# Softmax exponentials of the second sequence head by head on ScalarE, with new buffers and orders, in a decoder layer on eight cores

## The chip, the cores and the metric

One Trainium2 chip, all 8 cores. Each core computes two of the sixteen sequences by itself; the cores don't talk to each other. The metric is the device time of the slowest core in microseconds, as a median of several executions. A core has five engines with queues of their own, which meet only by semaphores: TensorE (PE in the profile, its weight loads PEld), VectorE (DVE), ScalarE (ACT), GpSimd (POOL) and SyncE (SP), which here starts the DMAs.

## The reference, cut to what matters

```python
# x: 16 x 256 x 256, ctx: 16 x 77 x 256, all float32
a = softmax(x @ x.T, axis=1) @ x                 # self-attention without weights, per sequence
x1 = layernorm(x + a)
Q, K, V = heads(x1 @ w_q.T), heads(ctx @ w_k.T), heads(ctx @ w_v.T)   # 16 heads of 16
s = where(mask, -1e9, Q @ K.T / 4)               # per head 256 x 77
att = softmax(s, axis=-1) @ V
x2 = layernorm(x1 + (att @ w_o.T + b_o))
light = gelu(rms_norm(x2) * g_l @ w1_l + b1_l) @ w2_l + b2_l          # hidden 128
heavy = gelu(rms_norm(x2) * g_h @ w1_h + b1_h) @ w2_h + b2_h          # hidden 1024; every row is routed
out = layernorm(x2 + light + heavy)
```

## The kernel before, in words

A core holds 512 rows: two sequences, each two tiles of 128 rows, numbered t = 0 to 3; tiles 0 and 1 are the first sequence, 2 and 3 the second. Weights, inputs and all intermediate results stay in SBUF; the only stores are the four result tiles. There are three stages, A (self-attention and its layer norm), B (attention over the 77 context rows, its projection and the second norm), and C (feed-forward with 9 blocks of 128 hidden columns for each sequence, n = 0 to 17, and the last norm). The feed-forward weights and activations are split into a rounded high part and a low rest (w1_h and w1_l, xn_h and xn_l, hid_h and hid_l), and each product is three matmuls.

There is no planner in the code. Each engine's queue is a list of calls written out by hand at the end of its function (POOL from L382, ACT from L549, DVE from L840, PE from L1192), and each call waits on semaphores for its data and counts up one of its own. The PE list also has explicit waits between calls. An engine takes its list strictly in order, so a call that waits holds up all that stand behind it.

Stage B for a tile t and a half gr of its heads (8 heads of 77 keys, 616 columns, in rows of 80) goes like this. PE: turn_x1, query, score. ACT or DVE copy between them (copy_x1t, high_q). DVE: mask_scores (L725, writes probs in SBUF) and row_maxima (L731). POOL: shift (L351) subtracts each head's maximum from its 77 columns in place. ACT: exponentials (L474), one Exp over 128x616. PE: turn_probs (L1087) turns the probabilities in four fills k = 0 to 3, ACT or DVE copies them back (copy_pt, L482 and L805), and PE multiplies with the values (attend). For tiles 0 and 1 the row sums come out of that product and DVE divides afterwards (inverse_sums, normalise); then PE turns the result (turn_att). For tiles 2 and 3 DVE sums first (sums L735, invert L739), POOL scales the probabilities (scale, L358), and attend_turned (L1117) gives the result already turned. Then high_att (a copy), project_out (L1135), b_residual, statistics, moments, args, floor_variance (DVE), power (POOL, L340, one over the root for both norms), rms_norm (DVE), b_norm (ACT), turn_xn (PE, L1142), high_xn (ACT) and low_xn (DVE).

Stage C: up (L1158, 6 matmuls), gelu (ACT, L534, in PSUM), high_hidden (ACT L546 or DVE L827), low_hidden (DVE L785), down (L1167, 6 matmuls). The hidden blocks lie in a ring of 4 slots, so block n waits for down(n - 4). Of the weights, w1 is scaled by the norm's gamma (scale_w1), split high (high_w1 on ACT) and low (low_w1 on POOL, L374), and w2 split alike (high_w2, low_w2 L379). POOL's list mixes the shifts and scales with these low parts, add_bo (L346), add_b2 (L369) and the powers.

x1T, qT, pT and attT have two buffers, used by t % 2, so a copy for tile t waits until tile t - 2 has been read. Tuples at the head of the file (L68 to L99) say which PSUM bank each result goes to and which engine does a copy (0 is ACT, 1 DVE, 2 POOL).

## Time and profile before

| What | us |
|---|---|
| runs (median; lowest, highest) | 77.42; 77.26, 77.94 |
| the profiled execution, its own time | 77.14 |
| its span, first to last instruction, slowest core | 75.4 (cores 74.6 to 75.4) |
| PE busy in the span | 67.1 (89%) |
| DVE, POOL, ACT busy | 53.7, 42.5, 40.7 |
| mean granted TensorE clock, by core | 0.983 to 1.000 |

The time of a run is the device time of the slowest core; the span lies inside it, so 1.7 us of the 77.14 lie around the span. A busy PE means that some matmul is in its pipeline: two matmuls overlap, and the step from one start to the next is shorter than the length that is shown for one. In a timeline row of several instructions the time goes from the first start to the last end.

### The profile page before, as it was taken

What the parts mean: (1) busy time and instruction counts of PE and PEld (TensorE: products, weight loads), DVE (VectorE), ACT (ScalarE), POOL (GpSimd) and SP (SyncE); (2) the same over time, 40 slices, a digit from 0 to 9 for tenths busy, and PEclk for the clock granted to TensorE, in tenths of its full rate; (3) what the DMA queues carried; (4) which work ended last, traced back from release to release, by engine and by line L of the source; (5) the groups of instructions that cost most, each with busy time, mean ns of one, the idle gap of its engine ahead of it and who ended that gap; (6) DMA issues with size and microseconds to landing.
All of it is one profiled execution on the core that took longest, in us unless ns stands there. A gap on an engine that the chain in (4) does not pass through costs nothing.

```text
span 75.4 us, 1639 instructions; the slowest of 8 cores (74.6 to 75.4 us)
## 1 busy us (share of the span) xinstructions
PE 67.1 (89%) x568; PEld 58.8 (78%) x568; DVE 53.7 (71%) x149; ACT 40.7 (54%) x91; POOL 42.5 (56%) x63
## 2 busy tenths in 40 slices
PE   5992999999999999998899999999999999999400
PEld 2370788889989898895677799899999999999300
DVE  0025366989999999999988811988886993185960
ACT  5205195029949983984573699666261976420000
POOL 6700001533999999999999999991570050000230
PEclk9999999999999999999999999999999999999999
DMA  0899889999710000000000000000000004000013
GB/s 4 268 150 210 269 224 329 330 304 291 284 48 4 0 0 9 0 0 4 0 0 0 4 9 0 0 0 0 0 0 9 0 0 139 0 0 0 0 40 103
DMA packets 3432, 5.72 MB, mean 76 GB/s; under 512 B 736, under 2 KB 1376, under 8 KB 3424
## 3 DMA queue, kind: packets, MB, share of 16 engines
q1 hardware_dynamic: 3424, 5.62, 25.9%
q8 instruction: 4, 0.07, 0.4%
q14 instruction: 4, 0.03, 0.2%
HBM read 5.09 MB, written 0.52 MB: 74 GB/s over the span
## 4 chain that ended last, share of the span: by engine, by line
PE 45%; POOL 21%; DMA 12%; SPq 8%; issue 5%; DVE 3%; ACT 2%; POOLq 1%; ACTq 0%
PE psum L1158 17%; PE psum L1167 16%; DMA w_f<-w_first 12%; POOL probs L351 10%; POOL w_l L374 4%; PE psum L1135 4%; PE psum L1087 3%; PE psum L1117 3%; POOL w_l L379 2%; POOL x_bo L346 2%; POOL probs L358 2%; PE psum L1142 1%; SPq L293 1%; ACT w_h L512 1%; SPq L296 1%
## 5 line engine op out<-in xcount | busy, mean ns | idle before, releaser
L340 POOL TENSOR_TENSOR rstd<-var_in,neg_half 128x1 f32<-128x1 f32 (+1 forms) x12 | 7.2, 610 | 27.0 <-DVE var_in L673 26.8
L1158 PE MATMUL psum<-xn_h,w_h 128*128 128x256 f32 x36 | 10.4, 288 | 0.1
L1167 PE MATMUL psum<-w_h,hid_h 128*128 128x256 f32 x36 | 10.3, 285 | 0.1
L1167 PE MATMUL psum<-w_l,hid_h 128*128 128x256 f32 x36 | 10.2, 283 | 0.0
L1167 PE MATMUL psum<-w_h,hid_l 128*128 128x256 f32 x36 | 10.2, 282 | 0.0
L1158 PE MATMUL psum<-xn_h,w_l 128*128 128x256 f32 x36 | 10.1, 281 | 0.0
L1158 PE MATMUL psum<-xn_l,w_h 128*128 128x256 f32 x36 | 10.1, 281 | 0.0
L534 ACT ACTIVATE psum<-psum,small_c 128x256 f32<-128x256 f32 x18 | 7.7, 449 | 4.0 <-PE psum L1158 3.8
L351 POOL TENSOR_TENSOR probs<-probs,row_max 128x616 f32<-128x616 f32 x8 | 9.7, 1234 | 0.0
L827 DVE CAST hid_h<-psum 128x256 fp32r<-128x256 f32 x10 | 4.1, 415 | 5.9 <-ACT psum L534 3.2
L785 DVE TENSOR_TENSOR hid_l<-psum,hid_h 128x256 fp32r<-128x256 f32 x18 | 7.3, 420 | 1.1 <-ACT hid_h L546 0.9
L1167 PEld LDWEIGHTS psum<-w_h,hid_h 128*128 128x128 f32 x36 | 6.8, 190 | 0.3 <-issue 0.3
L1158 PEld LDWEIGHTS psum<-xn_h,w_h 128*128 128x128 f32 x36 | 6.8, 189 | 0.3 <-issue 0.3
L482 ACT ACTIVATE pT<-psum 128x384 f32<-128x384 f32 (+1 forms) x14 | 5.2, 448 | 3.4 <-PE psum L1087 3.4
L1158 PEld LDWEIGHTS psum<-xn_l,w_h 128*128 128x128 f32 x36 | 6.8, 188 | 0.0
L1158 PEld LDWEIGHTS psum<-xn_h,w_l 128*128 128x128 f32 x36 | 6.8, 188 | 0.0
L1167 PEld LDWEIGHTS psum<-w_l,hid_h 128*128 128x128 f32 x36 | 6.8, 188 | 0.0
L1167 PEld LDWEIGHTS psum<-w_h,hid_l 128*128 128x128 f32 x36 | 6.8, 188 | 0.0
L379 POOL TENSOR_TENSOR w_l<-w_f,w_h 128x256 fp32r<-128x256 f32 x9 | 6.7, 758 | 0.0
L374 POOL TENSOR_TENSOR w_l<-w_f,w_h 128x640 fp32r<-128x640 f32 (+1 forms) x4 | 5.6, 1418 | 1.2 <-ACT w_h L512 1.2
L474 ACT ACTIVATE probs<-probs 128x616 f32<-128x616 f32 x8 | 5.9, 732 | 0.8 <-POOL probs L351 0.8
L725 DVE TENSOR_TENSOR probs<-psum,limit 128x616 f32<-128x616 f32 x8 | 6.1, 789 | 0.2 <-PE psum L1072 0.2
(96 smaller groups left out, 161.9 us busy)
## 6 DMA issues: line engine op xcount, KB each, us to landing
w_f<-w SPq DMA_DIRECT2D x3, 384.0 KB, 10.2
wT<-w_att SPq DMA_DIRECT2D x4, 256.0 KB, 7.7
w_f<-w_first SPq DMA_DIRECT2D x1, 640.0 KB, 8.7
xT<-x_t SPq DMA_DIRECT2D x2, 256.0 KB, 4.5
xs<-x_tok SPq DMA_DIRECT2D x2, 256.0 KB, 5.2
w_f<-w_last SPq DMA_DIRECT2D x1, 512.0 KB, 9.7
out<-resid SPq DMA_DIRECT2D x4, 128.0 KB, 1.7
rows_b<-rows SPq DMA_DIRECT2D x1, 384.0 KB, 10.6
```

The lines of the kernel that those rows point to most:

```text
L340: g.tensor_tensor(rstd[:, stage, t, 0:n], var_in[:, stage, t, 0:n], neg_half[:, 0:n], ALU.pow).then_inc(rstd_ready[stage], 1)
L351: g.tensor_tensor(part, part, row_max[:, t, gr * GH:(gr + 1) * GH].unsqueeze(2).to_broadcast([P, GH, KEYS]), ALU.subtract).then_inc(shifte ...
L374: g.tensor_tensor(w1_l[:, d, cols], w1_f[:, d, cols], w1_h[:, d, cols].bitcast(F32), ALU.subtract).then_inc(w1_low, 1)
L379: g.tensor_tensor(w2_l[:, f], w2_f[:, f], w2_h[:, f].bitcast(F32), ALU.subtract).then_inc(w2_low[2], 1)
L474: s_.activation(part, part, ACT.Exp).then_inc(exped, 1)
L482: s_.activation(pT[:, t % 2, chunks.start:chunks.stop], bank(TURN_BANKS[n], len(chunks), P), ACT.Copy).then_inc(pt_copied[0], 1)
L534: s_.activation(hidden(n), hidden(n), ACT.Gelu, bias=small_c[:, f:f + 1]).then_inc(gelu_done, 1)
L725: v.tensor_tensor(of_blocks(t, gr), scores_of(t, gr).rearrange("p a (h k) -> p a h k", k=KEYS), limit[:, t].unsqueeze(1).unsqueeze(1).to_b ...
L785: v.tensor_tensor(hid_l[:, s], hidden(n), hid_h[:, s].bitcast(F32), ALU.subtract).then_inc(hid_low, 1)
L827: v.tensor_copy(hid_h[:, s], hidden(n)).then_inc(hid_high[1], 1)
L1158: e = t_.matmul(psum[:, UP_BANKS[n], 0:SEQ], w[:, d, cols], xp[:, b, d], start=(d == 0 and w is w1_h and xp is xn_h), stop=(d == DT - 1 an ...
L1167: e = t_.matmul(down_out(TOK * b + j), h[:, s, j * P:(j + 1) * P], w[:, f], start=(f == 0 and (b > 0 or j == 0) and h is hid_h and w is w2_h),
```

## The change

For the second sequence's four groups (tiles 2 and 3, both halves) POOL no longer shifts the scores. row_maxima writes the negated maximum, and exponentials does 8 ACTIVATEs of 128x77, one a head, with that maximum as bias, a pointer to one value for each partition. x1T, qT, pT and attT get a buffer for each tile, and the waits that guarded the two buffers go. The ring of hidden blocks gets 6 slots. pack_v moves from ACT to POOL. floor_variance counts up a semaphore of its own. The home tuples, the PSUM banks and all four lists are new; where a helper has no calls left on an engine (copy_x1t and high_att on DVE) it goes. The diff, cut: of the lists only the parts that matter for what follows; the STATS constant in it is 6 as before.

```diff
-RING = 4
+RING = 6
...
-X1T_HOMES = (1, 1, 1, 0)
-HIGH_Q_HOMES = (1, 0, 0, 0)
-PT_HOMES = (0, 0, 0, 0, 0, 0, 0, 0, 0, 0, 0, 0, 0, 0, 1, 1)
-HIGH_ATT_HOMES = (0, 0, 1, 0)
-HID_HIGH_HOMES = (1, 1, 1, 1, 0, 0, 0, 1, 1, 0, 0, 1, 0, 0, 1, 1, 0, 1)
-SHIFT_HOMES = (2, 2, 2, 2, 2, 2, 2, 2)
-A_SCALE_HOMES = (1, 0, 0, 0)
-W1_SCALE_HOMES = (1, 0, 1, 0, 1, 0)
+X1T_HOMES = (0, 0, 0, 0)
+HIGH_Q_HOMES = (0, 1, 0, 0)
+PT_HOMES = (0, 0, 0, 0, 0, 0, 0, 0, 0, 0, 0, 0, 0, 1, 0, 0)
+HIGH_ATT_HOMES = (0, 0, 0, 0)
+HID_HIGH_HOMES = (0, 0, 0, 0, 1, 1, 0, 1, 1, 0, 1, 0, 0, 0, 1, 1, 1, 0)
+SHIFT_HOMES = (2, 2, 2, 2, -1, -1, -1, -1)
+A_SCALE_HOMES = (1, 0, 1, 0)
+W1_SCALE_HOMES = (0, 0, 1, 1, 1, 1)
 BO_HOMES = (2, 2, 2, 2)
 W2_LOW_HOMES = (2, 2, 2, 2, 2, 2, 2, 2, 2)
 SCALE_HOMES = (2, 2, 2, 2)
-PACK_HOME = 0
+PACK_HOME = 2
 
 FIRST_TURNED = 2
 
+BY_HEAD = (False, False, False, False, True, True, True, True)
...
-        x1T = sb("x1T", [P, 2, DT, P])
-        qT = sb("qT", [P, 2, GROUPS, P])
+        x1T = sb("x1T", [P, TILES, DT, P])
+        qT = sb("qT", [P, TILES, GROUPS, P])
...
-                pool.wait_ge(var_ready[stage], n * (t + 1))
+                pool.wait_ge(var_ready[stage], t + 1)
+                if stage == B:
+                    pool.wait_ge(floor_ready, t + 1)
...
+            def pack_v():
+                pool.wait_ge(vbd_ready, len(SPREAD_CHUNKS))
+                g.tensor_copy(v_packed[:, :, :].rearrange("p c (s w) -> p c s w", w=DK), vbd[:, :, SEQS - 1, :, 0:DK]
+                              ).then_inc(v_packed_set[2], 1)
...
             shift(0, 0)
+            shift(0, 1)
             low_w2(0)
-            shift(0, 1)
-            low_w2(1)
-            join_b2()
             shift(1, 0)
             shift(1, 1)
+            low_w2(1)
             add_bo(0)
             add_bo(1)
-            shift(2, 0)
-            shift(2, 1)
-            shift(3, 0)
+            add_bo(2)
+            add_bo(3)
+            join_b2()
+            pack_v()
             scale(2, 0)
-            shift(3, 1)
             scale(2, 1)
+            low_w2(2)
             scale(3, 0)
             scale(3, 1)
             power(B, 0)
             power(B, 1)
-            low_w2(2)
             low_w2(3)
-            add_b2(0)
-            add_b2(1)
             low_w2(4)
             low_w2(5)
             low_w1(2)
             low_w1(3)
+            power(B, 2)
+            power(B, 3)
             low_w2(6)
             low_w2(7)
             low_w2(8)
-            add_bo(2)
-            add_bo(3)
-            power(B, 2)
-            power(B, 3)
+            add_b2(0)
+            add_b2(1)
             add_b2(2)
             add_b2(3)
             power(C, 0)
...
             def copy_x1t(t):
                 act.wait_ge(x1_turned, t + 1)
-                if t >= 2:
-                    act.wait_ge(q_ready, t - 1)
-                s_.activation(x1T[:, t % 2], bank(X1T_BANKS[t], DT, P), ACT.Copy).then_inc(x1t_copied[0], 1)
+                s_.activation(x1T[:, t], bank(X1T_BANKS[t], DT, P), ACT.Copy).then_inc(x1t_copied[0], 1)
...
             def exponentials(t, gr):
+                if BY_HEAD[GROUPS * t + gr]:
+                    act.wait_ge(maxed, GROUPS * t + gr + 1)
+                    for h in range(gr * GH, (gr + 1) * GH):
+                        part = probs[:, t, h * STRIDE:h * STRIDE + KEYS]
+                        e = s_.activation(part, part, ACT.Exp, bias=row_max[:, t, h:h + 1])
+                    e.then_inc(exped, 1)
+                    return
                 act.wait_ge(*after(shifted, SHIFT_HOMES, GROUPS * t + gr))
                 part = of_heads(t, gr)
                 s_.activation(part, part, ACT.Exp).then_inc(exped, 1)
...
             exponentials(0, 0)
             high_q(2)
-            pack_v()
             exponentials(0, 1)
             high_q(3)
             copy_pt(0, 0)
             copy_pt(0, 1)
+            exponentials(1, 0)
             copy_pt(0, 2)
+            exponentials(1, 1)
             copy_pt(0, 3)
-            exponentials(1, 0)
-            exponentials(1, 1)
+            exponentials(2, 0)
             copy_pt(1, 0)
             copy_pt(1, 1)
+            exponentials(2, 1)
             copy_pt(1, 2)
-            exponentials(2, 0)
+            copy_pt(1, 3)
             high_att(0)
-            copy_pt(1, 3)
-            exponentials(2, 1)
             exponentials(3, 0)
+            exponentials(3, 1)
+            high_att(1)
             copy_pt(2, 0)
             copy_pt(2, 1)
-            high_att(1)
-            exponentials(3, 1)
             copy_pt(2, 2)
             copy_pt(2, 3)
             copy_pt(3, 0)
-            copy_pt(3, 1)
+            copy_pt(3, 2)
+            copy_pt(3, 3)
             b_norm(0)
+            high_att(2)
             b_norm(1)
+            high_att(3)
             high_xn(0, 0)
             high_xn(0, 1)
-            high_att(3)
-            scale_w1(5)
             high_w1(2)
             high_w1(3)
             gelu(0)
+            high_hidden(0)
             gelu(1)
+            high_hidden(1)
             gelu(2)
+            high_hidden(2)
             gelu(3)
-            gelu(4)
-            high_hidden(4)
-            gelu(5)
-            gelu(6)
-            gelu(7)
-            gelu(8)
-            high_hidden(5)
-            high_hidden(6)
+            high_hidden(3)
             b_norm(2)
             b_norm(3)
             high_xn(1, 0)
             high_xn(1, 1)
...
             def row_maxima(t, gr):
                 dve.wait_ge(masked, GROUPS * BIASED[:t].count(False) + gr + 1)
-                v.tensor_reduce(row_max[:, t, gr * GH:(gr + 1) * GH], of_heads(t, gr), AX_X, ALU.max).then_inc(maxed, 1)
+                v.tensor_reduce(row_max[:, t, gr * GH:(gr + 1) * GH], of_heads(t, gr), AX_X, ALU.max,
+                                negate=BY_HEAD[GROUPS * t + gr]).then_inc(maxed, 1)
 
             def sums(t, gr):
                 dve.wait_ge(exped, GROUPS * t + gr + 1)
...
             row_maxima(2, 1)
             mask_scores(3, 0)
+            mask_scores(3, 1)
+            sums(2, 0)
             inverse_sums(0)
             normalise(0)
+            invert(2, 0)
             row_maxima(3, 0)
-            mask_scores(3, 1)
-            sums(2, 0)
-            invert(2, 0)
-            row_maxima(3, 1)
             sums(2, 1)
             invert(2, 1)
+            row_maxima(3, 1)
             inverse_sums(1)
             normalise(1)
-            b_residual(0)
             sums(3, 0)
             invert(3, 0)
-            statistics(B, 0)
             sums(3, 1)
             invert(3, 1)
+            b_residual(0)
+            statistics(B, 0)
             moments(B, 0)
+            b_residual(1)
+            args(B, 0)
             floor_variance(0)
-            args(B, 0)
-            b_residual(1)
             statistics(B, 1)
             moments(B, 1)
             floor_variance(1)
             args(B, 1)
-            high_att(2)
+            copy_pt(3, 1)
             rms_norm(0)
             rms_norm(1)
-            copy_pt(3, 2)
-            copy_pt(3, 3)
+            scale_w1(4)
+            scale_w1(5)
             low_xn(0, 0)
             low_xn(0, 1)
-            scale_w1(4)
-            high_hidden(0)
+            b_residual(2)
+            statistics(B, 2)
+            moments(B, 2)
+            args(B, 2)
+            b_residual(3)
+            statistics(B, 3)
+            moments(B, 3)
+            args(B, 3)
+            floor_variance(2)
+            floor_variance(3)
             low_hidden(0)
-            high_hidden(1)
-            high_hidden(2)
             low_hidden(1)
             low_hidden(2)
-            high_hidden(3)
+            rms_norm(2)
+            rms_norm(3)
             low_hidden(3)
-            low_hidden(4)
-            b_residual(2)
-            statistics(B, 2)
...
             attend(0, 0)
+            pe.wait_ge(vbd_ready, 3)
+            turn_probs(0, 3)
             attend(0, 1)
-            attend(0, 2)
             pe.wait_ge(masked, 6)
             score(3)
-            attend(0, 3)
             pe.wait_ge(pt_copied[0], 2)
             turn_probs(1, 0)
             pe.wait_ge(pt_copied[0], 3)
             turn_probs(1, 1)
+            attend(0, 2)
+            attend(0, 3)
             pe.wait_ge(pt_copied[0], 4)
             turn_probs(1, 2)
             pe.wait_ge(pt_copied[0], 5)
             turn_probs(1, 3)
-            pe.wait_ge(att_ready, 1)
+            pe.wait_ge(masked, 8)
+            attend(1, 0)
             turn_att(0)
-            pe.wait_ge(pt_copied[0], 6)
-            attend(1, 0)
             attend(1, 1)
-            pe.wait_ge(pt_copied[0], 7)
-            project_out(0)
             attend(1, 2)
             attend(1, 3)
-            pe.wait_ge(masked, 8)
+            project_out(0)
             turn_probs(2, 0)
+            pe.wait_ge(pt_copied[0], 6)
+            turn_att(1)
+            pe.wait_ge(att_ready, 1)
             turn_probs(2, 1)
-            turn_att(1)
-            attend(2, 0)
+            pe.wait_ge(pt_copied[0], 7)
+            turn_probs(2, 2)
+            pe.wait_ge(pt_copied[0], 8)
+            turn_probs(2, 3)
             pe.wait_ge(att_high[0], 1)
             project_out(1)
-            pe.wait_ge(pt_copied[0], 8)
-            turn_probs(2, 2)
             pe.wait_ge(att_ready, 2)
-            turn_probs(2, 3)
+            attend(2, 0)
+            pe.wait_ge(att_high[0], 2)
+            turn_probs(3, 0)
             pe.wait_ge(pt_copied[0], 9)
-            turn_probs(3, 0)
+            turn_probs(3, 1)
             pe.wait_ge(pt_copied[0], 10)
-            turn_probs(3, 1)
-            attend(2, 1)
-            pe.wait_ge(att_high[0], 2)
             turn_probs(3, 2)
             pe.wait_ge(pt_copied[0], 11)
             turn_probs(3, 3)
+            attend(2, 1)
             pe.wait_ge(pt_copied[0], 12)
-            project_out(2)
+            attend(3, 0)
+            attend(3, 1)
             pe.wait_ge(pt_copied[0], 13)
             turn_xn(0, 0)
+            pe.wait_ge(pt_copied[1], 1)
+            turn_xn(0, 1)
             pe.wait_ge(pt_copied[0], 14)
-            turn_xn(0, 1)
-            pe.wait_ge(att_high[1], 1)
-            attend(3, 0)
-            attend(3, 1)
+            project_out(2)
+            pe.wait_ge(pt_copied[0], 15)
+            project_out(3)
             pe.wait_ge(x2_ready, 1)
             up(0)
-            pe.wait_ge(pt_copied[1], 1)
+            pe.wait_ge(att_high[0], 3)
             up(1)
             pe.wait_ge(x2_ready, 2)
-            project_out(3)
-            pe.wait_ge(pt_copied[1], 2)
             up(2)
+            pe.wait_ge(att_high[0], 4)
+            up(3)
             pe.wait_ge(xn_low, 1)
-            up(3)
-            pe.wait_ge(xn_low, 2)
-            up(4)
-            pe.wait_ge(att_high[0], 3)
             down(0)
-            pe.wait_ge(hid_low, 1)
-            up(5)
-            pe.wait_ge(hid_low, 2)
-            up(6)
-            pe.wait_ge(hid_low, 3)
-            up(7)
-            pe.wait_ge(hid_low, 4)
-            up(8)
             down(1)
             down(2)
+            pe.wait_ge(xn_low, 2)
+            turn_xn(1, 0)
             down(3)
+            pe.wait_ge(hid_low, 1)
+            turn_xn(1, 1)
...
```

## Rows read from the trace of the kernel before

**Rows 1.** Busy time by stage: from:to, length, busy us (xinstructions) of each engine, clock, DMA

```profile
24.60:34.70 10.10, 9.82 (x101) 8.84 (x99) 9.81 (x18) 7.78 (x17) 10.10 (x12) 1.00 0.01 2
34.70:43.00 8.30, 7.76 (x98) 5.75 (x98) 7.46 (x24) 4.69 (x12) 8.30 (x10) 1.00 0.00 0
...
48.00:69.60 21.60, 21.60 (x183) 21.60 (x183) 15.83 (x50) 10.47 (x26) 6.89 (x11) 1.00 0.04 13
```

**Rows 2.** Chain that ended last, in order of time: start us, us, what

```profile
7.68 8.70 DMA w_f<-w_first
...
18.55 3.07 POOL w_l L374 x2
...
27.20 1.24 POOL probs L351
...
29.82 3.55 POOL probs L351 x3
...
43.04 1.66 PE psum L1158 x12
44.70 0.86 PE psum L1135 x4
...
64.91 4.69 PE psum L1167 x39
```

**Rows 3.** Groups by line, ACT, shapes apart: count, busy us, mean ns, idle before

```profile
L474 ACT ACTIVATE probs<-probs 128x616 f32<-128x616 f32 x8 | 5.9, 732 | 0.8 <-POOL probs L351 0.8
...
L505 ACT ACTIVATE w_f<-w_f,small_c 128x512 f32<-128x512 f32 x3 | 2.1, 710 | 0.0
...
L498 ACT ACTIVATE x_scaled<-xs,inv_sum 128x256 f32<-128x256 f32 x3 | 1.5, 500 | 0.0
...
L439 ACT ACTIVATION_READ_ACCUMULATOR attn<-psum,neg_max 128x1 f32 x4 | 0.8, 192 | 0.0
```

**Rows 4.** Timeline of ACT: start us, us, instruction [idle before, releaser]

```profile
23.56 0.72 ACT L474 ACTIVATE probs<-probs 128x616 f32<-128x616 f32 x1
24.18 0.37 ACT L469 ACTIVATE qT<-psum 128x256 f32<-128x256 f32 x1
...
25.94 1.43 ACT L482 ACTIVATE pT<-psum 128x384 f32<-128x384 f32 x4
...
31.20 0.74 ACT L474 ACTIVATE probs<-probs 128x616 f32<-128x616 f32 x1
...
45.08 1.28 ACT L534 ACT_TABLE_LOAD   x1
46.37 1.91 ACT L534 ACTIVATE psum<-psum,small_c 128x256 f32<-128x256 f32 x5
```

**Rows 5.** Groups by line, POOL, shapes apart

```profile
L379 POOL TENSOR_TENSOR w_l<-w_f,w_h 128x256 fp32r<-128x256 f32 x9 | 6.7, 758 | 0.0
...
L335 POOL COPY vbd<-slot_mask 128x80 f32<-128x80 f32 x1 | 0.3, 323 | 0.0
```

**Rows 6.** Timeline of PE, output projection and attends of the second sequence

```profile
36.68 1.13 PE L1135 MATMUL psum<-wT,attT 128*128 128x256 f32 x4
...
41.88 1.08 PE L1117 MATMUL psum<-pT,v_packed 128*32 128x128 f32 x32
```

**Rows 7.** Timeline of DVE, 36.9 to 43.7 us

```profile
36.93 0.79 DVE L735 TENSOR_REDUCE exp_total<-probs 128x8 f32<-128x616 f32 x1
...
38.17 0.42 DVE L756 TENSOR_TENSOR psum<-psum,x_bo 128x256 f32<-128x256 f32 x1
...
39.39 0.14 DVE L673 TENSOR_SCALAR var_in<-mean_var 128x1 f32<-128x1 f32 x1
...
40.13 1.05 DVE L684 TENSOR_SCALAR xn<-psum,mean_var,rstd 128x256 f32<-128x256 f32 x2
...
42.19 0.76 DVE L772 TENSOR_TENSOR xn_l<-psum,xn_h 128x256 fp32r<-128x256 f32 x2 [0.21 <-ACT xn_h L528]
42.86 0.80 DVE L767 TENSOR_SCALAR w_f<-w_f,small_c 128x512 f32<-128x512 f32 x1
```

More of the change, by code:

```diff
@@ L489, in high_att @@
                     act.wait_ge(att_turned, t + 1)
-                if t >= 2:
-                    act.wait_ge(projected, t - 1)
-                s_.activation(attT[:, t % 2], bank(ATT_BANKS[t], GROUPS, P), ACT.Copy).then_inc(att_high[0], 1)
+                s_.activation(attT[:, t], bank(ATT_BANKS[t], GROUPS, P), ACT.Copy).then_inc(att_high[0], 1)
             def a_scale(t):
@@ L618, in _ @@
             high_xn(1, 1)
+            gelu(4)
+            gelu(5)
+            gelu(6)
+            high_hidden(6)
+            gelu(7)
+            gelu(8)
             gelu(9)
@@ L621, in _ @@
             gelu(10)
-            high_hidden(10)
             gelu(11)
+            high_hidden(11)
             gelu(12)
@@ L631, in _ @@
             gelu(17)
-            high_hidden(16)
+            high_hidden(17)
         @block.vector
@@ L975, in _ @@
             low_hidden(15)
+            high_hidden(16)
             low_hidden(16)
-            high_hidden(17)
             low_hidden(17)
@@ L1099, in attend @@
                     heads, first = CHUNK_HEADS[c], WINDOW[c]
-                    e = t_.matmul(psum[:, PV_BANKS[t], heads.start * VW:heads.stop * VW], pT[:, t % 2, c],
+                    e = t_.matmul(psum[:, PV_BANKS[t], heads.start * VW:heads.stop * VW], pT[:, t, c],
                                   vbd[:, c, t // TOK, heads.start - first:heads.stop - first].rearrange("p h c -> p (h c)"),
```

238 lines of the change are left out of this document (107 added, 131 removed).

## Prediction

> **What bounds the kernel now.** I read the busy time by stage first. From 24.6 to 43.0 us, the attention over the context, GpSimd (POOL) is busy in every microsecond, and TensorE (PE) in 17.58 of 18.4; from 48.0 to 69.6 us, the feed-forward part, PE has no gap at all [rows 1]. So the end is set by when the feed-forward part starts and by what PE must issue after it; ScalarE (ACT), 7.78 of 10.1 us busy and then 4.69 of 8.3, is the engine with room. Next the chain that ended last: the load of w1 lands at 16.38 us, two weight corrections on POOL end at 21.62, then come the shifts of the scores on POOL, and from 43 us PE [rows 2]. That is the chain that the change cuts: the four shifts of the second sequence, 1.24 us each, go from POOL to ACT. The reader is to see that a chain through POOL is removed, and that the same work comes back on ACT at another price.
>
> **The price of one exponential by head.** Before, eight heads are one ACTIVATE of 128x616, 0.73 us, and the next one starts 0.62 us after it, so 0.10 us overlap [rows 3, 4]. After, they are eight ACTIVATEs of 128x77 with a per-partition pointer. No row has that shape. The nearest are the two with a pointer from SBUF to SBUF: 0.500 us at 256 columns and 0.710 at 512, so 0.82 ns a column and, 179 columns below 256, 0.353 us for one at 77 [rows 3]. Less the overlap of 0.10, one starts 0.25 us after the other: 2.0 us a group in place of 0.62, and 5.5 us more on ACT for four groups. Bounds: below, 0.077 us (the wide form's price per column, no fixed cost), 0.62 us a group; above, 0.353 us, no overlap, 2.8 us a group. I take 0.25, as its rows are nearest in operands and memory.
>
> Two rules of the Trainium skill pull apart here. "ScalarE: Activation LUTs", section "What happens when an exp ACTIVATE runs" (Step-by-step), has scale and bias done in the same instruction at no charge of their own; by that rule a group would stay near its 0.62 us, which is rival 1 below. The same page, section "What ACT_TABLE_LOAD costs", gives an ACTIVATE with a pointer bias a fixed 280 ns and an overlap of about 93 ns, an estimate of 0.25 us between two of 77 columns; the 0.500 us row at 256 columns agrees with it.
>
> **The walk, part by part.** Times are of the profiled execution; a handover between engines costs about 0.07 us in these rows, and a copy can begin about 0.2 us after the last matmul of its group is issued.
>
> Start to 28.2 us. The new orders ahead of the scores gain little: PE is nearly gapless there, and w1 still lands at 16.38 us. POOL's first correction starts at about 18.8 us (18.55 before; two take 3.05), then four shifts of the first sequence at 1.18 us from start to start and one low_w2 at 0.7, without the second low_w2 and join_b2 that stood between them [rows 2, 5]: the last ends at 27.3 instead of 28.4. ACT does exponentials(1, 1) (0.62) and copy_pt(0, 3) (0.26) and begins exponentials(2, 0) at 28.2, where before it began at 31.2 [rows 4].
>
> 28.2 to 38.1 us. From here ACT does not wait. In its new order: exponentials(2, 0) 2.0 to 30.2; two copies, 0.37 and 0.26 (four in a row took 1.43 [rows 4]), to 30.8; exponentials(2, 1) to 32.8; two copies and high_att(0), 0.89, to 33.7; exponentials(3, 0) and (3, 1) to 37.7; then high_att(1), done at 38.1. Behind those instructions wait: on PE, turn_probs(1, 3) and attend(1, 0) for the copy at 30.7, attend(1, 2) for the one at 33.3 and project_out(1) for high_att(1); on VectorE (DVE), sums(2, 0) for the first group and, behind it in the same queue, the normalise(0) that PE's turn_att(0) needs. By the issue lengths of PE's groups this leaves PE idle about 0.9, 0.2, 0.9 and 1.5 us. project_out(1) is issued at 38.1 where it was at 36.7 [rows 6].
>
> 38.1 us to the feed-forward part. DVE ends sums(3, 1) and invert(3, 1), 0.95 us after the last exponential ends at 37.8, at 38.8; then, in the new order, b_residual(0), statistics and moments of tile 0 (1.1), b_residual(1), args and floor of tile 0, and statistics to args of tile 1 (1.4), to 41.25, and copy_pt(3, 1) to 41.65 [rows 7]. PE's attend(3, 0) stands behind that copy: 41.7, two attends at 0.58 (32 matmuls from 41.88 to up(0) at 43.04), two turn_xn 0.44, then project_out(2) and (3), 0.86 each, both now ahead of up(0) [rows 2, 6]. That gives up(0) at 45.0. DVE's own path ends there too: power(B, 1) on POOL is done at about 41.9, rms_norm(1) at 42.7 (two take 1.05), two scale_w1 at 0.78 to 44.3, two low_xn 0.76 to 45.0 [rows 7]. Before, up(0) was at 43.04, with project_out(3), 0.86, still to come [rows 2].
>
> Feed-forward part. Before, 43.04 to 69.60, where tile 2's last matmul ends, is 26.56; less that project_out(3), 25.7 [rows 2]. Before, PE lost about 0.5 us there ahead of the first down, as the table load (1.28) and the first gelu were late [rows 4]. After, I count 0.05 to 0.07 ahead of each of the first three downs, as gelu and high_hidden now alternate on ACT at 0.75 a pair against 0.71 for a down, and 0.3 to 0.4 at turn_xn(1, 0) and down(3), which wait for power(B, 2) and (B, 3) behind low_w1 on POOL: about 0.1 more than before in all. So the same matmul ends at 45.05 + 25.7 + 0.1 = 70.85, against 69.60, and the list behind it is unchanged. Sum: 1.25 us later.
>
> Priced at nothing. Six ring slots and one buffer per tile take away waits for down, pv_done, scored and projected; PE is gapless in the feed-forward part, which hides those waits now [rows 1], so no gain; the loss could only be by the order. pack_v on POOL: between 0.32 us (the copy of 128x80) and 1.55 (a 128x640 correction), 1.0 taken [rows 2, 5]; POOL then comes to scale(2, 0) at 32.4, and PE wants its result at 35.3; with that cover gone it would cost its length. Freed POOL time, 4.7 us, is worth nothing as long as ACT is late. The extra semaphore of floor_variance: one handover at most, 0.07 either way. The new DVE and PE orders ahead of 24.6 us: between a loss of 0.3 and a gain of 0.5; zero taken, since w1 and POOL set 27.3.
>
> The sum is made against the profiled execution's 77.14 us (span 75.4 and 1.7 around it): 78.4. Its time is 0.28 below the median of the runs shown, 77.42, which the sum leaves alone; 78.4 is 1.3% above that median. About 1% is what a measurement of this kernel can tell from no change.
>
> **Rivals.**
> 1. The bias is free and the heads cost by their columns (the other side: faster). A group then takes 0.62 us as before, and POOL's 4.7 us really leave the path. The same walk: exponentials(3, 1) end at 34.4, project_out(1) at 35.5, copy_pt(3, 1) at 39.0, up(0) at 42.5, 1.3 us before the 43.8 that would keep the old end: 75.8. It decides from about 0.16 us a head downwards (between 0.077 and 0.25, up(0) moves from 42.5 to 45.05). For it: the accumulator reads of one column take only 0.19 us each [rows 3]; against it: both pointer rows, which keep a fixed cost of about 0.29.
> 2. A smaller fixed cost. The gelus, with a pointer but in PSUM, follow each other at (1.91 - 0.45) / 4 = 0.365 us at 256 columns [rows 4], so 0.22 at 77; 32 heads at 0.03 less is 1.0 us: 77.4, no change that can be told. Against it: probs lie in SBUF.
> 3. No overlap between small ACTIVATEs on one tile: 0.10 more a head, 3.2 us on ACT's unbroken stretch: 81.6. Against it: the wide exponentials overlap with what follows them.
>
> **How the numbers follow.** Forecast (0.25 us a head, ACT's stretch unbroken): 0.54, with 77.8 to 79.1 of its own for the walk's handovers. Rival 2: 0.22. Rival 1: 0.17. Rival 3: 0.07. The range goes down to 75.9, by rival 1, which leaves half of it out, and up to 79.9, short of rival 3. Slower by over 1% (above 78.2): 0.47 of the forecast and rival 3, 0.54; within 1%: rival 2 but 0.02 and the forecast's low end, 0.27; faster: rival 1 and that 0.02, 0.19.
>
> **What would show it.** In the profile after: 32 ACTIVATEs of 128x77 at about 0.35 us each and 0.25 from start to start; ACT at nine tenths or more from 28 to 38 us and POOL no longer full there; PE gaps that end with copies by ACT (pT, attT), the longest ahead of project_out(1) at about 38; up(0) near 45; the feed-forward part again without gaps. A head at 0.16 us or less, or a feed-forward start before 43.8, makes the prediction wrong.

## The result, and the profile after

| | before | after |
|---|---|---|
| runs, us (median; lowest, highest; count) | 77.5; 77.26, 77.94; 4 | 80.13; 79.7, 80.89; 4 |
| the profiled execution, us | 77.14 | 80.89 |
| its span, slowest core (fastest), us | 75.4 (74.6) | 79.0 (76.2) |

The change makes the kernel slower: 1.0352 times the time of before, 95% interval 1.0269 to 1.0435. (All ratios leave out executions in which the cores of one die, four of the eight, were slower at a lower clock than those of the other; of the eight of e1b_filler below that leaves two.)

The page of the profile after, slowest core: ACT's busy tenths and the granted TensorE clock, in tenths of full speed, in 40 slices, and the group of the new exponentials, which answers to [rows 3].

```profile
ACT  5116563119939799999781999985743069610000
...
PEclk9999999999999999975559999999999999999999
...
L476 ACT ACTIVATE probs<-probs,row_max 128x77 f32<-128x77 f32 x32 | 8.3, 372 | 0.0
```

The 32 ACTIVATEs are there, 372 ns each, with no idle time before any. New is the row PEclk: over four slices (about 34 to 41 us) the clock falls to half, 1.2 GHz in place of 2.4. Before, it was full all through that stretch [rows 1].

The same stages as [rows 1], for the slowest core (1), and then the second stage for core 0, the fastest:

```profile
24.60:34.70 10.10, 8.97 (x96) 7.97 (x95) 9.22 (x16) 9.61 (x31) 9.62 (x12) 0.99 0.01 2
34.70:43.00 8.30, 8.30 (x48) 7.25 (x49) 5.31 (x16) 6.12 (x23) 4.40 (x5) 0.60 0.00 0
48.00:69.60 21.60, 21.58 (x182) 21.34 (x181) 15.29 (x46) 13.39 (x32) 9.01 (x13) 1.00 0.04 14
```

```profile
34.70:43.00 8.30, 8.30 (x99) 6.94 (x98) 6.62 (x20) 6.89 (x24) 6.20 (x8) 0.81 0.00 1
```

On core 1 TensorE (PE) seems fully busy from 34.7 to 43.0 us, but got 48 instructions started, where core 0 got 99: most of that busy time is work at half speed (mean clock 0.60 there, 0.81 on core 0). ScalarE (ACT) is at 9.61 of 10.1, GpSimd (POOL) falls to 4.40 of 8.3 in the second stage, and the feed-forward stage has no gap.

The chain that ended last, core 1, against [rows 2]:

```profile
17.63 1.43 issue
...
29.44 1.99 ACT probs L476 x8
31.42 0.64 ACT pT L487 x2
32.06 2.00 ACT probs L476 x8
34.06 0.38 ACT pT L487
34.49 2.35 PE psum L1085 x10
36.84 1.86 PE psum L1119 x4
...
68.48 4.69 PE psum L1151 x39
```

POOL's shifts are gone from the chain. In their place stand two groups of exponentials with copies behind them, and then PE instructions: project_out(0), four matmuls, takes 1.86 us (2.05 in its row of the timeline below). The four of project_out(1) spanned 1.13 in [rows 6]. The last piece is as long as before, 4.69 us, and ends 3.57 us later (73.17 against 69.60).

ACT's timeline, against [rows 4], on core 1 and then on core 0:

```profile
29.32 2.10 ACT L476 ACTIVATE probs<-probs,row_max 128x77 f32<-128x77 f32 x8
...
34.84 4.12 ACT L476 ACTIVATE probs<-probs,row_max 128x77 f32<-128x77 f32 x16
39.80 0.38 ACT L495 ACTIVATE attT<-psum 128x256 f32<-128x256 f32 x1 [0.84 <-PE psum L1111]
```

```profile
27.92 2.11 ACT L476 ACTIVATE probs<-probs,row_max 128x77 f32<-128x77 f32 x8
...
33.45 4.11 ACT L476 ACTIVATE probs<-probs,row_max 128x77 f32<-128x77 f32 x16
37.44 0.39 ACT L495 ACTIVATE attT<-psum 128x256 f32<-128x256 f32 x1
```

Eight heads take 2.10 us, so one starts (2.10 - 0.37) / 7 = 0.25 us after the other. On core 0 high_att(1) follows the last exponential at once; on core 1 it waits 0.84 us for PE, and VectorE (DVE), in [rows 7] without such a wait, waits for project_out(1):

```profile
42.26 0.43 DVE L764 TENSOR_TENSOR psum<-psum,x_bo 128x256 f32<-128x256 f32 x1 [1.23 <-PE psum L1119]
```

PE's timeline, against [rows 6], on core 1 and on core 0 (the last row of each is the first matmul of up(0)):

```profile
31.85 0.44 PE L1071 MATMUL psum<-ident,probs 128*128 128x128 f32 x2 [0.34 <-ACT pT L487]
...
34.49 2.35 PE L1085 MATMUL psum<-vbd,pT 128*128 128x34 f32 x10 [0.75 <-ACT pT L487]
36.65 2.05 PE L1119 MATMUL psum<-wT,attT 128*128 128x256 f32 x4
...
47.45 0.47 PE L1142 MATMUL psum<-xn_h,w_h 128*128 128x256 f32 x1
```

```profile
33.09 1.30 PE L1085 MATMUL psum<-vbd,pT 128*128 128x34 f32 x10 [0.75 <-ACT pT L487]
...
44.42 0.47 PE L1142 MATMUL psum<-xn_h,w_h 128*128 128x256 f32 x1
```

Core 1 microsecond by microsecond (PE busy is the second number, PEclk the third from the end):

```profile
33.00:34.00 1.00, 0.74 (x6) 0.63 (x6) 0.65 (x1) 1.00 (x6) 0.93 (x1) 1.00 0.00 0
34.00:35.00 1.00, 0.51 (x3) 0.51 (x3) 0.87 (x2) 1.00 (x5) 0.29 (x1) 0.76 0.00 0
35.00:36.00 1.00, 1.00 (x6) 1.00 (x6) 0.79 (x2) 1.00 (x5) 0.79 (x1) 0.50 0.00 0
```

PE waits for copies that stand behind exponentials on ACT (the two waits in brackets above), and the clock falls to 0.50 right after. The ten attends that need 1.30 us on core 0 need 2.35 on core 1. From the end of the last exponential to up(0), core 0 takes 44.42 - 37.56 = 6.86 us and core 1 47.45 - 38.96 = 8.49: the clock costs core 1 1.63 us. (Core 0 fell too, from 34 to 38 us, but there ACT was last anyway.) All eight cores fell; on three (0, 3 and 4) the clock was back within 0.7 us of the last exponential's end, and this stretch takes 6.86 us, on the other five it takes 8.2 to 8.5.

Core 1 also begins these exponentials 1.40 us later than core 0. Two ACT rows of core 1 show from where:

```profile
17.47 1.01 ACT L508 ACTIVATE w_f<-w_f,small_c 128x128 f32<-128x128 f32 x2 [2.25 <-DMA w_f<-w_first]
18.39 0.57 ACT L460 ACTIVATE v_sb<-psum 77x512 f32<-77x512 f32 x1
```

In the new ACT list the copy of V stands behind two parts of scale_w1, which wait for the load of w1; before, it stood ahead of them. That load landed late on core 1, V's copy came at 18.39 (core 0: 16.88), and PE, whose next work is spread_v(0), stood still for the 1.43 us of "issue" in the chain; it went on at 19.06, 0.10 after that copy ended. The 2.8 us between the spans of core 1 and core 0 are these 1.40 and 1.63, less about 0.2 behind the start of up(0).

### The profile page after: what moved, and what is told of

Read it like the earlier page. It is cut to its first block, busy times and chain, and to the rows that moved or that the text cites. A ratio compares the mean times of both kernels' runs of the same rounds, so it can differ in the third digit from the quotient of the medians.

```text
span 79.0 us, 1651 instructions; the slowest of 8 cores (76.2 to 79.0 us)
## 1 busy us (share of the span) xinstructions
PE 69.7 (88%) x568; PEld 61.7 (78%) x568; DVE 53.9 (68%) x144; ACT 46.5 (59%) x123; POOL 38.9 (49%) x60
## 4 chain that ended last, share of the span: by engine, by line
PE 73%; ACT 9%; DMA 7%; issue 3%; DVE 2%; SPq 1%; POOLq 1%; POOL 1%
PE psum L1142 16%; PE psum L1151 15%; DMA xT<-x_t 7%; PE psum L1119 6%; PE psum L1071 5%; ACT probs L476 5%; PE psum L1045 5%; PE psum L995 5%; PE psum L1025 3%; PE psum L1085 3%; PE psum L1056 3%; ACT pT L487 3%; PE psum L1101 3%; PE psum L984 3%; PE psum L1012 2%
## 5 line engine op out<-in xcount | busy, mean ns | idle before, releaser
L1151 PE MATMUL psum<-w_h,hid_l 128*128 128x256 f32 x36 | 10.1, 280 | 0.0
L1142 PE MATMUL psum<-xn_h,w_l 128*128 128x256 f32 x36 | 10.1, 280 | 0.0
L1142 PE MATMUL psum<-xn_l,w_h 128*128 128x256 f32 x36 | 10.1, 280 | 0.0
L476 ACT ACTIVATE probs<-probs,row_max 128x77 f32<-128x77 f32 x32 | 8.3, 372 | 0.0
L1071 PE MATMUL psum<-ident,probs 128*128 128x128 f32 x40 | 7.3, 317 | 0.3 <-ACT pT L487 0.3
L487 ACT ACTIVATE pT<-psum 128x384 f32<-128x384 f32 (+1 forms) x15 | 6.1, 440 | 2.2 <-PE psum L1071 2.1
L1085 PE MATMUL psum<-vbd,pT 128*128 128x34 f32 (+1 forms) x40 | 6.1, 300 | 0.7 <-ACT pT L487 0.7
L1071 PEld LDWEIGHTS psum<-ident,probs 128*128 128x128 f32 x40 | 5.6, 167 | 1.4 <-issue 0.7
```

Source lines behind the costliest of these rows:

```text
L476: e = s_.activation(part, part, ACT.Exp, bias=row_max[:, t, h:h + 1])
L487: s_.activation(pT[:, t, chunks.start:chunks.stop], bank(TURN_BANKS[n], len(chunks), P), ACT.Copy).then_inc(pt_copied[0], 1)
L1071: e = t_.transpose(psum[:, TURN_BANKS[n], i * P:(i + 1) * P], probs[:, t, c * P:(c + 1) * P], ident[:, :])
L1085: e = t_.matmul(psum[:, PV_BANKS[t], heads.start * VW:heads.stop * VW], pT[:, t, c], vbd[:, c, t // TOK, heads.start - first:heads.stop - ...
L1142: e = t_.matmul(psum[:, UP_BANKS[n], 0:SEQ], w[:, d, cols], xp[:, b, d], start=(d == 0 and w is w1_h and xp is xn_h), stop=(d == DT - 1 an ...
L1151: e = t_.matmul(down_out(TOK * b + j), h[:, s, j * P:(j + 1) * P], w[:, f], start=(f == 0 and (b > 0 or j == 0) and h is hid_h and w is w2_h),
```

## The experiments

Two theories. Heads: the price of 32 small ACTIVATEs on ACT makes the loss. Clock: PE's waits for them let the granted clock fall, and that comes on top. Rivals: the new orders cost by themselves; the pointer as bias is what is dear.

**e3_head_only.** The kernel before, with the exponentials of the change and nothing else of it.

```diff
-SHIFT_HOMES = (2, 2, 2, 2, 2, 2, 2, 2)
+SHIFT_HOMES = (2, 2, 2, 2, -1, -1, -1, -1)
+BY_HEAD = (False, False, False, False, True, True, True, True)
...
-            shift(2, 0)
-            shift(2, 1)
-            shift(3, 0)
             scale(2, 0)
-            shift(3, 1)
             scale(2, 1)
...
```

> The kernel before with only the exponentials by head in it (row_maxima negated, four shifts off POOL), all else as before. Theory heads: ACT's stretch gets 5.6 us longer with no order made for it, so at least as slow as the changed kernel: 79.5 to 81.5, and the clock falls. Rival, orders: 77 to 78, as POOL's four shifts of 1.2 us go from the chain.

81.29 us, 1.0504 [1.0463, 1.0545]. The heads alone cost more than the whole change, so its orders give some back. The clock matters little here: core 0, at 1.00 throughout this stage, spans 79.1 us, and core 5, which was at 0.50 from about 34 to 41 us, 79.4. With the old orders PE has room after its waits: core 0 still waits 1.05 us there for a scale, until 42.97 us, and on core 5, where PE was slower until then, that wait is gone.

**e5_wide.** The changed kernel with one Exp over 128x616 in place of eight; it leaves out the subtraction of the maximum in the second sequence.

```diff
-                    for h in range(gr * GH, (gr + 1) * GH):
-                        part = probs[:, t, h * STRIDE:h * STRIDE + KEYS]
-                        e = s_.activation(part, part, ACT.Exp, bias=row_max[:, t, h:h + 1])
-                    e.then_inc(exped, 1)
+                    part = of_heads(t, gr)
+                    s_.activation(part, part, ACT.Exp).then_inc(exped, 1)
```

> The changed kernel with one wide ACTIVATE of 128x616 a group in the second sequence and no bias: it leaves out the subtraction of the maximum there (which cancels in the quotient), on any engine. So a head costs 0.077 us and not 0.25, all else equal. Theory heads, by the walk of the prediction: up(0) at about 42.5 and a time near 75.8, with the clock at 1.00; that is rival 1 with its price made true. Rival, orders: the lists hold the kernel; 78.5 or more.

76.34 us, 0.9862 [0.9807, 0.9916], with a mean clock of 0.980 or more on every core. The forecast's rival 1, in which a group costs its 0.62 us, gave 75.8.

**e6_group_max.** The changed kernel with one maximum for a group of eight heads in place of one a head, as the bias of one wide ACTIVATE (it changes which maximum is subtracted; the softmax stays the same).

```diff
+                    part = of_heads(t, gr)
+                    s_.activation(part, part, ACT.Exp, bias=row_max[:, t, gr * GH:gr * GH + 1]).then_inc(exped, 1)
...
+                    v.tensor_reduce(row_max[:, t, gr * GH:gr * GH + 1], probs[:, t, gr * GK:(gr + 1) * GK], AX_X, ALU.max,
+                                    negate=True).then_inc(maxed, 1)
```

> The changed kernel with one maximum for each group of eight heads (negated, over 640 columns with the zero padding) and one wide ACTIVATE of 128x616 with that maximum as pointer bias, in the second sequence; it subtracts the group's maximum where the reference subtracts each head's, which cancels in the quotient. The pointer adds about 0.1 us to a wide exponential: 0.71 us a group from start to start. Theory heads: close to the kernel with the wide exponential without bias (76.3): 76.3 to 77.0, the clock at 1.00. Rival, that the pointer bias is the dear part and not the number of instructions: 78 or more.

76.30 us, 0.9882 [0.985, 0.9914]. Its ACT rows, by group and then in the timeline of core 1:

```profile
L475 ACT ACTIVATE probs<-probs,row_max 128x616 f32<-128x616 f32 x4 | 3.3, 824 | 0.8 <-DVE row_max L739 0.8
```

```profile
34.32 0.82 ACT L475 ACTIVATE probs<-probs,row_max 128x616 f32<-128x616 f32 x1 [0.81 <-DVE row_max L739]
```

The pointer costs 824 - 732 = 92 ns an instruction [rows 3]; eight instructions in place of one are the price. ACT now waits 0.81 us for a maximum, so DVE may be next; no run tests that.

**e7_group_max_all.** The same for both sequences: BY_HEAD is True in all eight places, and the last four shifts leave POOL's list.

> The same with the group's maximum as bias in both sequences, no shift on POOL at all, lists else as in the changed kernel. The chain of two weight corrections and four shifts on POOL no longer sets the first exponential; ACT's high_w2 and DVE's mask and maxima do. If that chain was what bound the start: another 0.5 to 1.5 us, 75.0 to 76.2. If PE's own work and DVE hold it, no difference from the kernel with the group's maximum in the second sequence alone.

76.14 us, 0.9866 [0.9835, 0.9897], faster than both kernels, but not to be told from e6_group_max: under the new orders the first sequence's shifts were no bound.

**e8_before_group_max.** The kernel before with the group maximum in the second sequence, and its old lists, ring and buffers.

> The kernel before with its own lists, buffers and ring; only the second sequence's four shifts go from GpSimd, and one maximum per group of eight heads is the bias of the wide exponential (it changes which maximum is subtracted). Theory lists-idle (the new orders and buffers bring little by themselves; what made the kernel with the group maximum faster is that the chain through GpSimd is gone): the same 75.8 to 76.6 as the changed lists with the same exponentials, which took 76.3. Rival lists-needed (the old orders keep POOL's chain as the bound, since other engines' lists were arranged to meet it): 77.0 to 77.5, as before.

77.19 us, 1.0008 [0.9986, 1.0029]. The theory written for it missed and the rival holds: the chain through POOL goes and nothing comes of it. POOL and ACT on core 2, and the first stage of [rows 1] on core 0:

```profile
32.39 1.23 POOL L360 TENSOR_TENSOR probs<-probs,exp_inv 128x616 f32<-128x616 f32 x1 [3.27 <-DVE exp_inv L748]
```

```profile
29.39 1.15 ACT L485 ACTIVATE pT<-psum 128x384 f32<-128x384 f32 x3 [0.90 <-PE psum L1096]
30.42 0.83 ACT L473 ACTIVATE probs<-probs,row_max 128x616 f32<-128x616 f32 x1
```

```profile
24.60:34.70 10.10, 10.05 (x102) 9.01 (x101) 9.83 (x19) 7.72 (x17) 6.36 (x8) 1.00 0.01 2
```

POOL idles 3.27 us, and exponentials(2, 0) start at 30.42 (31.20 before, [rows 4]), behind copies that wait for PE, in the old order of ACT's list; PE is now busy for 10.05 of the 10.1 us. The new lists, buffers and ring turn the free time into 1.2% (e6_group_max); without them it is worth nothing.

**e10_before_group_max_all.** As e8_before_group_max, for both sequences.

> As the kernel before with the group maximum, for both sequences, so that no shift is left on GpSimd. Theory chain (the first sequence's exponentials no longer wait for w1's landing, the two weight corrections and four shifts, and DVE and TensorE are next): 74.5 to 76.0. Rival other-bound (masks and maxima on DVE set the time by then, as in the changed lists where this brought nothing over the second sequence alone): within 0.5% of the run with the second sequence alone.

77.53 us, 1.0045 [1.0017, 1.0072]: the theory missed here too, and the rival (within 0.5%) holds.

**e1b_filler.** The changed kernel with 26 matmuls of ones, which nothing reads, where PE waits.

```diff
+            def keep_busy(n, target):
+                for _ in range(n):
+                    t_.matmul(psum[:, target, 0:D], ones[:, 0:P], ones[:, 0:D], start=True, stop=True)
...
             turn_probs(1, 2)
+            pe.wait_ge(masked, 8)
+            keep_busy(6, PROJECT_BANKS[0])
             pe.wait_ge(pt_copied[0], 5)
             turn_probs(1, 3)
-            pe.wait_ge(masked, 8)
...
             attend(1, 1)
+            keep_busy(8, PROJECT_BANKS[0])
             attend(1, 2)
...
             pe.wait_ge(att_high[0], 1)
+            keep_busy(12, PROJECT_BANKS[1])
             project_out(1)
```

> The changed kernel with 26 extra bf16 matmuls of 256 columns on PE (6 ahead of turn_probs(1, 3), 8 ahead of attend(1, 2), 12 ahead of project_out(1)), in the places where PE waits for ACT's copies; their result is written over later and read by nobody. Theory clock: of the 2.6 us lost, about 1.3 is ACT's direct delay and about 1.4 comes through PE's granted clock, which fell to 0.50 at about 34 us for 3 to 7 us. With PE kept at work the clock stays at 1.00 from 30 to 42 us on most cores, up(0) starts about 7.2 us after the last small exponential starts, on every core (up to 8.9 in the changed kernel), and the time is 78.4 to 79.0. Rival, the clock's fall is hidden behind ACT: within 0.5 of 80.1.

1.0258 [1.0217, 1.03], from two executions of 78.96 and 79.28 us: 0.9% of the 3.5 comes back, by these two against after's median 1.0 us. The interval overlaps a little with the change's own (1.0269 to 1.0435), so the times alone do not settle it; the rows do. Core 6 in the microseconds where the changed kernel fell, and the first matmul of its up(0):

```profile
34.00:35.00 1.00, 1.00 (x11) 1.00 (x10) 0.97 (x3) 1.00 (x5) 0.35 (x1) 1.00 0.00 0
35.00:36.00 1.00, 1.00 (x7) 0.86 (x7) 0.91 (x3) 1.00 (x5) 1.00 (x2) 1.00 0.00 0
```

```profile
45.27 0.47 PE L1142 MATMUL psum<-xn_h,w_h 128*128 128x256 f32 x1
```

The clock stays at 1.00, and up(0) comes 6.86 us after the last exponential ends (at 38.41), what core 0 of the changed kernel had. On all eight cores of this execution the clock stays at 1.00 from 24 to 46 us and the stretch is 6.85 to 6.87 us; in the changed kernel it was 8.2 to 8.5 on five. So the clock is what those five lost there. The time is just above theory clock's 78.4 to 79.0, and the rival's 80.1 is out.

**e4_tile3_wide.** The changed kernel with heads one by one for tile 2 only; tile 3 has the wide form with the group maximum.

```diff
+                    if t == 3:
+                        part = of_heads(t, gr)
+                        s_.activation(part, part, ACT.Exp, bias=row_max[:, t, gr * GH:gr * GH + 1]).then_inc(exped, 1)
+                        return
...
```

> The changed kernel with heads one by one for tile 2 alone: tile 3's two groups are one ACTIVATE of 128x616 each, with one maximum per group of eight heads as bias (this changes which maximum is subtracted, not the softmax). Theory stretch (the extra time of the heads counts only as far as it makes ScalarE the last of three engines; with 2.75 us off its unbroken stretch the last exponential ends near 35.0, up(0) comes 7.2 to 7.6 us behind it at 42.2 to 42.6, and TensorE keeps its clock at 1.00): 76.4 to 77.0, near the kernel with all groups wide. Rival linear (each head costs the same wherever it stands, half of the 3.8 us between the changed kernel and the one with wide exponentials): 78.2.

79.78 us, 1.0334 [1.0283, 1.0385]: neither theory's number. Half of the heads are gone and the time is nearly that of all 32. The cores tell why; core 6 (span 74.6) and core 5 (span 78.0) of one execution:

```profile
32.00:33.00 1.00, 0.41 (x5) 0.30 (x3) 0.57 (x2) 1.00 (x5) 0.96 (x1) 1.00 0.00 0
33.00:34.00 1.00, 0.84 (x8) 0.84 (x8) 0.97 (x3) 1.00 (x4) 0.12 (x1) 1.00 0.00 0
34.00:35.00 1.00, 1.00 (x8) 0.95 (x8) 0.95 (x3) 0.83 (x2) 1.00 (x1) 1.00 0.00 0
```

```profile
32.00:33.00 1.00, 0.68 (x6) 0.56 (x6) 0.61 (x1) 1.00 (x6) 0.99 (x1) 1.00 0.00 0
33.00:34.00 1.00, 0.56 (x5) 0.56 (x6) 0.92 (x3) 1.00 (x5) 0.23 (x1) 1.00 0.00 0
34.00:35.00 1.00, 1.00 (x7) 1.00 (x7) 0.77 (x2) 0.83 (x2) 0.84 (x1) 0.54 0.00 0
...
40.00:42.00 2.00, 2.00 (x23) 1.23 (x22) 0.76 (x4) 0.09 (x1) 0.07 (x1) 0.78 0.00 0
```

Both cores have the same wait of 0.75 us ahead of attend(1, 2). Core 6 keeps 1.00 and starts up(0) at 42.93; core 5 is at half until about 41 us and starts it at 46.43. With ACT no longer last, the fall costs all that it takes from PE: 3.2 us of the 3.5 between the two (10.81 against 7.59 us from the last exponential's end to up(0)). The two other cores that kept their clock have 7.60 too, the four others that fell, for a shorter time, 9.1 to 9.2. Five of the eight cores fell, and the time is the slowest core's.

**e4f_filler.** e4_tile3_wide with the first two of the three fillers of e1b_filler (6 and 8). The wait for masked, which stands further ahead in both, can only hold PE up earlier.

> The kernel with heads one by one for tile 2 alone, plus 14 filler matmuls of bf16 ones that nothing reads, in TensorE's queue where it waits for copies: 6 ahead of turn_probs(1, 3), 8 ahead of attend(1, 2). Without them it took 79.8 us; its cores 1, 3 and 6, whose granted clock stayed at 1.00 until up(0), spanned 74.6 to 75.2, and the others, which fell to 0.50, 76.0 to 78.0. Theory clock (the fall alone makes the difference): all eight cores at 1.00 from 24 to 70 us, spans of 74.5 to 75.5, 76.4 to 77.2 us. Rival work (the spread between cores is something else, and the clock only goes with it): 79 to 80 again; fillers that stand in the way add up to 1.5 us.

76.95 us, 0.9993 [0.9961, 1.0025]; in the profiled execution the spans are 74.0 to 74.7 on all eight cores. Core 6 in the microsecond of the wait:

```profile
33.00:34.00 1.00, 1.00 (x11) 1.00 (x10) 0.97 (x3) 1.00 (x3) 0.30 (x1) 1.00 0.00 0
```

The clock stays at 1.00 on all eight cores, and up(0) comes 7.59 or 7.60 us after the last exponential on each. As theory clock had it: 14 matmuls whose result nothing reads take 2.8 us away.

**e2_pool_shift, e2b_pool_shift, e2c_pool_shift, e2cf_filler.** The changed kernel with all shifts on POOL again and wide exponentials: what do the new orders and buffers cost alone? POOL's list had to be written anew for this. The constants, and the last version of the list where it differs from the changed kernel's:

```diff
-SHIFT_HOMES = (2, 2, 2, 2, -1, -1, -1, -1)
-BY_HEAD = (False, False, False, False, True, True, True, True)
+SHIFT_HOMES = (2, 2, 2, 2, 2, 2, 2, 2)
+BY_HEAD = (False,) * 8
...
-            low_w2(1)
             add_bo(0)
-            add_bo(1)
-            add_bo(2)
-            add_bo(3)
-            join_b2()
+            shift(2, 0)
+            shift(2, 1)
             pack_v()
+            add_bo(1)
+            shift(3, 0)
             scale(2, 0)
+            shift(3, 1)
             scale(2, 1)
-            low_w2(2)
...
             power(B, 1)
+            add_bo(2)
+            add_bo(3)
+            low_w2(1)
+            low_w2(2)
             low_w2(3)
-            low_w2(4)
-            low_w2(5)
...
             power(B, 3)
+            low_w2(4)
+            low_w2(5)
...
+            join_b2()
```

> The changed kernel with only the exponentials undone: all eight shifts on POOL and eight wide exponentials, POOL's list ordered for that; buffers, banks and the lists of ACT, DVE and PE stay those of the changed kernel. Theory heads: the loss is ACT's 32 small ACTIVATEs, so without them the time is 77 to 78 and the granted clock stays at 1.00 between 30 and 42 us. Rival, orders: the new lists of DVE and PE lose by themselves; 79 or more.

> The changed kernel with all eight shifts back on POOL and eight wide exponentials; buffers, banks and the lists of ACT, DVE and PE stay those of the changed kernel. In POOL's list add_bo(1) now stands in the wait ahead of shift(3, 0), and add_bo(2) and (3) right behind power(B, 1); in the first try they stood behind low_w1(3), and b_residual(2), which the changed DVE list has ahead of low_hidden(0), waited 4.6 us for them. Theory heads: the loss is ACT's 32 small ACTIVATEs, so 77.0 to 78.0 here, and the clock stays at 1.00 between 30 and 42 us. Rival, orders: 79 or more.

> The changed kernel with all eight shifts on GpSimd and wide exponentials, as in the run with add_bo moved, and with power(B, 2) and (B, 3) ahead of low_w2(4) and (5) on GpSimd. Theory lists-heads (of the 2.4 us that that run lost against before, 1.4 us were the wait of turn_xn(1, 0) for power(B, 2) behind those low parts, and 0.9 to 1.0 remains): 78.0 to 78.6. Rival clock or landing (the loss is elsewhere and the order on GpSimd is not it): 79.4 to 80.0 again.

> The changed lists with all shifts on GpSimd (79.1 us, seven cores at 75.0 to 75.6 and one at 77.1, on which the granted clock fell to 0.50 after 1.5 us without a matmul), plus 14 such fillers ahead of turn_probs(2, 2). Theory clock: no core falls, spans of 75.0 to 75.6 on all eight, 76.8 to 77.4 us, no difference from the kernel before, so that the new orders and buffers cost nothing by themselves. Rival work: 79 to 80 again.

The first took 85.53 us, where 77 to 78 was expected: add_bo(2) stood behind low_w1(3), b_residual(2) waited for it 4.6 us on DVE ahead of low_hidden(0), and PE starved. The second, with add_bo moved, took 79.72 us, 1.0307 [1.0254, 1.0359], 2 us over what was expected; PE's waits, 46 to 52 us, core 6:

```profile
PE psum L1130 <- DVE xn L695: 1.4, 1, 1.4
```

turn_xn(1, 0) waits for power(B, 2), behind low parts that the new list had put there. The third moves two of those back and still took 79.12, 1.0262 [1.0226, 1.0297], where 78.0 to 78.6 was expected. In the profiled execution seven of its cores span 75.0 to 75.6 us, much as the kernel before does; the eighth, core 2, spans 77.1:

```profile
36.00:37.00 1.00, 0.00 (x0) 0.00 (x0) 0.37 (x1) 1.00 (x3) 1.00 (x2) 1.00 0.00 0
37.00:38.00 1.00, 0.84 (x5) 0.87 (x6) 0.95 (x3) 0.68 (x3) 1.00 (x2) 0.72 0.00 0
38.00:39.00 1.00, 1.00 (x5) 0.82 (x4) 0.61 (x2) 0.64 (x2) 1.00 (x2) 0.50 0.00 0
```

On every core PE waits about 1.5 us there for scale(2, 1) (1.47 on core 3), and on this one the clock falls. The fourth adds 14 fillers in that wait: 78.15 us, 1.0111 [1.0055, 1.0167], in the profiled execution (77.48 us) no core falls and all span 75.1 to 75.6. That is over half of the loss, yet above the 76.8 to 77.4 expected. Two of its executions have one core at 76.2 or 76.3 us, and no profile shows why. And 1.9 to 2.0 us of its time lie around the span, where the kernel before has 1.7. Most executions on the new lists and buffers have 1.8 to 2.1 there, most on the old lists 1.7, whatever their exponentials; why is not shown. So the rival, new orders that cost by themselves, is left open for shifts on POOL; with the exponentials wide and those shifts gone the same lists are the faster ones (e5_wide, e6_group_max).

## Why the prediction failed

**What bounds the kernel.** The prediction saw the chain through POOL as the one that the change cuts. It was not the only late one: PE was busy in 17.58 of 18.4 us of the same stretch [rows 1], and e8_before_group_max, which takes the four shifts away and changes no order, is at 1.0008, with PE busier still and ACT behind it.

**The price of a head.** Right: 0.25 us from start to start as forecast, 372 ns long against 0.353. Rival 1 (price by columns) is out, and e5_wide and e6_group_max show what it would have been worth: 76.3 us, so that the heads, with the clock that they lose, cost 3.8. A pointer costs 92 ns in e6_group_max. The Trainium skill, "ScalarE: Activation LUTs", section "What ACT_TABLE_LOAD costs", gives about 93 ns for a pointer operand; the 92 agrees with it.

**The walk to up(0).** Where the next two points cost nothing, it held: core 0 has exponentials(2, 0) at 27.92 (forecast 28.2), project_out(1) at 38.16 (38.1), up(0) at 44.42 (45.0) and a span of 76.2 us (75.4 + 1.25 = 76.65). That core's clock fell too; that it was back in time is luck, not a part of the walk.

**PE's waits: the step that failed.** The sum counted them by their own length, "0.9, 0.2, 0.9 and 1.5 us", and let PE go on afterwards at the durations of [rows 2, 6], which were taken at a clock of 1.00. Two that the rows show were shorter, 0.34 and 0.75, and the longest, forecast ahead of project_out(1), is not there, as PE at half clock was still busy (with the clock kept, in e1b_filler, 12 fillers of 1.50 us in all fit into it). What the waits did to the matmuls behind them stood in no term: the granted clock fell to 0.50 on every core of the profiled execution, and on core 1 it took 1.63 us from the path. No row of before could price it: PE's waits from 24 to 43 us there are up to 0.47 us, with the clock at 1.00 on every core. But a fall was not among the unknown costs either, and the range ended at 79.9. The fillers show it as the cause: they take 2.8 us away in e4f_filler, and in e1b_filler the 6.86 us come back on every core. That run is at 79.1, the upper end of the forecast's own range and 0.7 above its 78.4. Of these, 0.3 lies around the span, which the sum left at 1.7 us; the rest is not accounted for.

**The orders ahead of the scores: priced at nothing, and not nothing.** The sum let w1 land at 16.38 us as before and took zero for these orders, with 0.3 as the most that they could lose. V's copy now waits on ACT for w1's landing, which before held up POOL and DVE but not this copy. Where w1 lands late, PE stands still: 1.43 us on core 1 of the profiled execution, 0.28 and 0.63 on cores 2 and 3. In the ten other profiles with this ACT list scale_w1 starts between 15.2 and 16.8 us, and PE waits on one core, 0.24 us; so this belongs to the 80.89 of the profiled execution, and what it adds to the median of 80.13 is not known. Why w1 landed late there is not shown, and moving the copy alone was not tried.

**The feed-forward part.** Right: from up(0) to where tile 2's last matmul ends core 1 takes 73.17 - 47.45 = 25.7 us (forecast 25.7 + 0.1), nearly without a gap, and pack_v took POOL 0.73 us (1.0 was taken; [rows 5] had the bound below).

The sign came from a price that was right; the size missed because one term, the clock, was not in the sum, and in the profiled execution because another, the orders ahead of the scores, stood in it at zero.

## What to carry to other kernels

A change that makes TensorE wait in short pieces can cost more than the pieces: price it twice, once with TensorE's pace kept and once with the stretch behind the wait at half clock, and remember that with eight cores the slowest one counts. The second price counts only where TensorE has no room left afterwards (e4_tile3_wide against e3_head_only). Splitting one ACTIVATE into eight for the sake of a per-head bias costs 1.4 us a group here; one bias for the whole group keeps the subtraction at 92 ns. A chain that one engine's rows show as late can be cut without any gain while another engine's list is as late: see whether a second engine is also without gaps before counting the cut.

## What was not expected of the hardware

The granted clock fell to 0.50 after waits of 0.34 and 0.75 us, with PE still busy for 0.68 and 0.56 of the two microseconds ahead of the fall on core 5 of e4_tile3_wide (core 6, with 0.41 and 0.84, kept its clock). It did so on some cores and not on others that ran the same instructions with the same waits: five of eight in e4_tile3_wide, one of eight in e2c_pool_shift, all eight in the profiled execution of the changed kernel. Nor did the length of one wait decide it: core 0 of e3_head_only kept 1.00 through waits of 1.25, 0.98, 0.59 and 1.05 us between 32 and 43 us, and core 1 of the changed kernel kept it where PE stood still for 1.43 us ahead of spread_v(0). Once down, it stayed low for 3 us (core 0 of the changed kernel) to 7 us (core 5 of e4_tile3_wide), although PE was busy all that time. From 24 to 42 us no core fell in the profiled executions of the three runs with fillers. The Trainium skill, "TensorE: Matmul & The Clock Gate", section "Part 1: The HAM clock gate", has the same two levels and says that the moment at which the clock rises differs from run to run of one kernel. Here it differs from core to core: about 38 us on core 0 of the changed kernel, about 41 on core 1.
